# An adaLN transformer layer on one core: expert rows that carry the residual, plain scatters, and pieces of neighbouring batches at other steps

## The chip, the core and the metric

The kernel runs on one core of a Trainium2 chip. A core has a matrix engine (TensorE, PE in the rows; its weight loads are PEld), a vector engine (VectorE, DVE), an activation engine (ScalarE, ACT), GpSimd (POOL), and SyncE (SP), which only issues transfers. Each works through its own queue in order and waits on semaphores. The metric is the device time of one execution in microseconds (us); lower is better.

## The reference

```python
x = L0_attn_x                                   # 16 batches x 512 tokens x 128
mod = (silu(c) @ wmod).reshape(16, 6, 1, 128)   # sa, ca, ga, sb, cb, gb; |ga|, |gb| at least 0.25
h = layernorm(x) * (1 + ca) + sa
x = x + ga * attention(h)        # 16 heads of 8; q and k RMS-normed, weights qn_w, kn_w; softmax; Wo
h = layernorm(x) * (1 + cb) + sb
shared = (silu(h @ shared_gate_w) * (h @ shared_up_w)) @ shared_down_w     # inner size 256
logits = h @ gate_w                                                        # 32 experts
e, score = argmax(logits), sigmoid(max(logits))
routed = (silu(h * score @ routed_gate_w[e]) * (h * score @ routed_up_w[e])) @ routed_down_w[e]
return x + gb * (shared + routed)
```

Every token (8192 in all) goes to one expert, chosen by argmax. All inputs and outputs are float32.

## The kernel before

The kernel is written engine by engine: each engine has one function, in which the instructions stand in the order of its queue, with semaphore waits written by hand. Nothing is scheduled by a compiler. It has three parts.

**The attention batches.** A loop over the 16 batches, unrolled (`attend`). In PE's queue a batch is 32 steps (`PAIRS`), numbered s. Step s computes the scores of two heads for 128 keys (`scores`, L1220) into one of two PSUM tiles `sc`. ACT takes their exponentials (`exps`, L551) into `arena`; a score pair must wait until the exponentials two steps before it have freed the PSUM tile. Every odd step also multiplies the values of a group of four heads (`values`, L1231), two steps behind the exponentials. Between these, pieces of the *next* batch (`nxt`: transposes of h into `ps_a`, whose copy is `hT`; the q, k, v projection, L1165; the transposes of the stacked q and k, L1181, whose copies into `arena` are DVE's L762) and pieces of the *previous* batch (`prev`: output projection, L1253, transposes of its h, `tT`; logits, L1265; shared gate/up products in four steps, L1292 and L1293; counts of the routing, L1275 to L1278; shared down products, L1300) stand at fixed steps. Constants such as `FFN_SLOTS`, `STACK_SLOTS`, `LOGIT_SLOTS` and `PROJECT_SLOTS` name the steps; ACT uses the same numbers. `transpose_o` (L1239) and `normalise` (L789, L791) finish a group of four heads; `evacuate` is ACT's copy between them. DVE has its own order of the same pieces in its `attend`: `c_residual` (L803 and following), the inverse root of the RMS norm (`a_inverse_rms`, twelve dependent operations), `c_route` (argmax), `c_find_place` (L858 to L872, the row of each token in its expert's region), the four `c_ffn_act` (L878, L881, on the one PSUM bank `ps_a`), `a_stack_low` (L755, the low halves of the split q and k), `c_shared` (L886, L889, the shared part added to `z`, which holds x of all batches).

**The routing.** POOL makes for each token a row of 260 words (h times score, the gate gb, the token's number; the product is L480) and scatters the four tiles of a batch to the experts' regions in DRAM (`c_scatter`, L488, an indirect transfer of 128 rows). SP stores each batch's `z` to the output. After the last batch DVE and PE make a table: for each tile of 128 rows its first row and its expert. As an expert's number of tokens is no multiple of 128, 128 rows of padding are written behind each region's last token, 32 stores in all, issued by SP, ACT and POOL (`pad_regions`, L330) once the counts are known. SP loads no tile before they have landed.

**The experts.** A loop of rounds of eight tiles (`later_rounds`). SP loads a tile's rows (L413), PE transposes them (L1390), multiplies gate and up (L1404), transposes the activation (L1411) and multiplies down (L1418). DVE makes the activation (L1081, L1085), a copy (L1091) and the product with the gate (`m_scale`, L1098, into `o_tok`, four buffers). POOL scatters the tile *onto* the output, adding to it (L521, `compute_op=ALU.add`).

Of the kernel before, what the change touches and what calls it, by code (L numbers as in the profile page):

```python
# [29 lines left out]
ALU = mybir.AluOpType  # L30
# [19 lines left out]
ROW = 2 * D + 4  # L50
ROW_ID = 2 * D
# [34 lines left out]
def layer(nc, x, Wq, Wk, Wv, Wo, qn_w, kn_w, gate_w, sg_w, su_w, sd_w, rg_w, ru_w, rd_w, c, wmod, out):  # L86
    ctx = ExitStack()
    with ctx:
# [3 lines left out]
        def sem(name):  # L92
# [30 lines left out]
        first_tile = sb("first_tile", [1, E])  # L123
# [3 lines left out]
        pad_rows = sb("pad_rows", [128, ROW])  # L127
# [44 lines left out]
        tmp_c = sb("tmp_c", [128, T, D])  # L172
        stats_c = sb("stats_c", [128, T, 6])
# [19 lines left out]
        e_cnt = sb("e_cnt", [E, 1])  # L193
        e_cnt_i = sb("e_cnt_i", [E, 1], I32)
        e_tiles_i = sb("e_tiles_i", [E, 1], I32)
        e_tiles = sb("e_tiles", [E, 1])
        e_end = sb("e_end", [E, 1])
        past = sb("past", [E, TABLE])
        t_nth = sb("t_nth", [1, TABLE])
        t_pair = sb("t_pair", [1, TABLE])  # L200
        t_pair_i = sb("t_pair_i", [1, TABLE], I32)
        t_odd = sb("t_odd", [1, TABLE])
        t_step_rows = sb("t_step_rows", [1, TABLE])
        t_row = sb("t_row", [1, TABLE])
        t_exp = sb("t_exp", [1, TABLE])
# [3 lines left out]
        pad_at = sb("pad_at", [1, E])  # L209
        pad_at_i = sb("pad_at_i", [1, E], I32)  # L210
# [6 lines left out]
        mx = [stack_words[:, i * ROW:(i + 1) * ROW] for i in range(R - 1)] + [hT[:, 0:ROW]]  # L217
# [19 lines left out]
        wT_ps, wT_done, cmax_step, dummy_out = map(sem, ("wT_ps", "wT_done", "cmax_step", "dummy_out"))  # L237
# [28 lines left out]
        CONSTANTS = 15  # L266
# [57 lines left out]
        def pad_regions(eng, experts, done):  # L324

            with eng.Fori(experts[0] // PADS, experts[1] // PADS) as i:
                _, ats = nc.values_load_multi_w_load_instructions(pad_at_i[0:1, bass.ds(i * PADS, PADS)], engines=(eng.engine,),
                                                                  min_val=0, max_val=ALL_ROWS)
                for at in ats:
                    eng.dma_start(rows_dram[bass.ds(at, 128), :], pad_rows[:, :]).then_inc(done, 16)  # L330

# [7 lines left out]
        def _(sp):  # L339
# [29 lines left out]
            def store_z(b):  # L369

                sp.wait_ge(c_z, b.at(2, 2))
                alone(sp)
                sp.dma_start(out[row_of(b)].rearrange("o (t p) d -> p (o t) d", p=128), z[:, tiles_of(b), :]).then_inc(z_out, 16)

            def attend(b, p, later, first):
                if later > 1:
                    load_mod_a(b.plus(2))
                load_mod_c(b)
                if first:
                    sp.dma_start(wgu[:, :, 0:I], rg_w.rearrange("e h i -> h e i")).then_inc(exp_w_in, 16)  # L380
                    sp.dma_start(wgu[:, :, I:], ru_w.rearrange("e h i -> h e i")).then_inc(exp_w_in, 16)
                if not first:
                    store_z(b.plus(-1))

# [19 lines left out]
            sp.wait_ge(pad_out, 16 * PAD_POOL[0])  # L404
            sp.wait_ge(pad_out_pool, 16 * (E - PAD_POOL[0]))
            sp.wait_ge(c_scat, 16 * T * NB)
            sp.wait_ge(dummy_out, 16)
# [9 lines left out]
            store_z(Step(NB - 1))  # L417
# [8 lines left out]
        def _(pool):  # L426
# [5 lines left out]
            pl.memset(pad_rows[:, :], 0.0).then_inc(pool_start, 1)  # L432
# [5 lines left out]
            pl.iota(first_row[:, :], [[CAP, E // 2], [CAP - 1, 2]], 0, 0, allow_small_or_imprecise_dtypes=True).then_inc(pool_const, 1)  # L438
            pl.iota(direction[:, :], [[0, E // 2], [-2, 2]], 1, 0, allow_small_or_imprecise_dtypes=True).then_inc(pool_const, 1)
            pl.iota(first_tile[:, :], [[CAP, E // 2], [CAP - 128, 2]], 0, 0, allow_small_or_imprecise_dtypes=True).then_inc(pool_const, 1)  # L440
# [28 lines left out]
            def c_make_rows(b):  # L469
# [4 lines left out]
                pl.tensor_copy(rows[:, :, D:2 * D], mod_c[:, 3:4, :].to_broadcast([128, T, D])).then_inc(c_rows, 1)  # L474
# [993 lines left out]
```

## Time and profile before

| | |
|---|---|
| runs: median (lowest to highest) | 987.08 us (986.96 to 987.70) |
| the profiled execution: own time, span | 988.72 us, 986.9 us |
| mean granted TensorE clock | 0.956 of full |
| busy share of the span: PE, ACT, DVE, POOL | 88%, 67%, 67%, 27% |

A busy share is a mean over stages of different kinds, so a stretch has to be read by itself. In the rows, out<-in are the program's names without buffer numbers; a bracket at the end is the time the engine stood idle before the instruction, and what ended that wait.

### The profile page before, as it was taken

How to read it: one execution, taken by the hardware profiler on the slowest of the kernel's cores; microseconds unless marked ns; L12 is line 12 of the kernel's file. 1: busy time of each engine (PE TensorE's matmuls, PEld its weight loads, DVE VectorE, ACT ScalarE, POOL GpSimd, SP SyncE). 2: the span in 40 equal slices, each digit the busy share in tenths (PEclk: the TensorE clock that was granted, in tenths of full speed). 3: DMA queues.
4: the chain of work that ended last, by engine and by line, in shares of the span. 5: the costliest groups of instructions: out<-in, count | busy, mean ns of one | idle time of the engine just before them, and what ended most of it. 6: DMA issues, size and time to landing. Idle time of an engine off the chain costs nothing.

```text
span 986.9 us, 19692 instructions
## 1 busy us (share of the span) xinstructions
PE 865.6 (88%) x5894; PEld 391.7 (40%) x5895; DVE 657.2 (67%) x2196; ACT 663.0 (67%) x1044; POOL 271.0 (27%) x306
## 2 busy tenths in 40 slices
PE   3789999999999999999999999999999666999993
PEld 1223434343433333334334343434333243666662
DVE  8445868676776768585858686867655444777772
ACT  1487787878787878787878778787878402444440
POOL 1000202020202121221203020202021231888886
PEclk8589999999999999999999999999999957999996
DMA  3860011010101010101010000101010564566652
GB/s 112 267 206 7 23 29 39 12 46 5 50 1 50 1 50 2 50 6 45 17 34 23 29 23 28 40 11 45 2 45 1 178 194 117 102 105 103 102 99 30
DMA packets 58098, 57.43 MB, mean 58 GB/s; under 512 B 7632, under 2 KB 49632, under 8 KB 58000
## 3 DMA queue, kind: packets, MB, share of 16 engines
q1 hardware_dynamic: 41648, 40.78, 14.6%
q0 software_dynamic: 15024, 13.94, 7.6%
q10 hardware_dynamic: 1328, 1.47, 0.5%
q8 instruction: 53, 0.87, 0.4%
q14 instruction: 45, 0.37, 0.1%
HBM read 34.80 MB, written 22.40 MB: 58 GB/s over the span
## 4 chain that ended last, share of the span: by engine, by line
PE 60%; DVE 16%; issue 10%; ACT 9%; DMA 2%; SPq 2%; POOL 0%; DVEq 0%; ACTq 0%; POOLq 0%
PE pv L1231 16%; PE sc L1220 9%; PE sc L1404 7%; ACT arena L551 6%; PE ps_a L1165 5%; PE ps_c L1300 3%; PE ps_a L1181 3%; PE ps_c L1253 2%; DVE ffn_t L878 2%; PE pv L1411 2%; PE ps_a L1418 2%; PE ps_c L1418 1%; PE pv L1239 1%; PE ps_c L1265 1%; DVE ffn_h L881 1%
## 5 line engine op out<-in xcount | busy, mean ns | idle before, releaser
L551 ACT ACTIVATE arena<-sc 128x1024 f32<-128x1024 f32 x512 | 508.4, 1030 | 126.5 <-PE sc L1220 126.4
L1231 PE MATMUL pv<-arena,vx 128*16 128x512 f32 x2048 | 272.7, 604 | 0.8 <-ACT arena L551 0.8
L1220 PE MATMUL sc<-arena 32*128 32x512 f16 x1024 | 182.2, 388 | 21.5 <-ACT arena L551 15.9
L521 POOL DMA_INDIRECT out<-o_tok,m_id x80 | 123.6, 1544 | 48.0 <-DVE o_tok L1098 32.0
L1220 PEld LDWEIGHTS sc<-arena 32*128 32x128 f16 x1024 | 44.7, 91 | 224.5 <-issue 100.3
L465 POOL TENSOR_SCALAR rstd_c<-mv_c 128x4 f32<-128x4 f32 x16 | 4.9, 308 | 337.4 <-DVE mv_c L814 337.4
L1404 PE MATMUL sc<-wgu,qk_sq 128*128 x160 | 87.6, 630 | 0.0
L488 POOL DMA_INDIRECT expert_rows<-rows,place_i x64 | 65.3, 1021 | 46.3 <-DVE place_i L872 31.7
L633 ACT ACTIVATE qk<-sc 128x256 f32<-128x256 f32 x80 | 30.7, 384 | 53.5 <-PE sc L1404 33.8
L709 DVE TENSOR_TENSOR qk<-ps_a,wn_all 128x256 f32<-128x256 f32 x61 | 25.6, 420 | 57.7 <-ACT qk_sq L556 57.7
L1165 PE MATMUL ps_a<-wT,hT 128*128 128x384 f32 x122 | 57.1, 551 | 7.5 <-DVE hT L704 7.5
L762 DVE COPY arena<-ps_a 128x1024 f16<-128x1024 f16 x46 | 31.7, 689 | 44.8 <-PE ps_a L1181 44.8
L477 POOL TENSOR_SCALAR score<-score 128x4 f32<-128x4 f32 x16 | 3.1, 192 | 195.7 <-ACT score L580 195.7
L1292 PE MATMUL ps_a<-tT,sg_sb 128*128 128x256 f32 x128 | 46.5, 446 | 11.7 <-DVE ffn_h L881 11.7
L1231 PEld LDWEIGHTS pv<-arena,vx 128*16 128x16 f32 x2048 | 33.5, 94 | 57.6 <-issue 48.0
L1181 PE MATMUL ps_a<-ident_h,stack 128*128 128x128 f16 x368 | 29.2, 224 | 19.4 <-DVE stack L755 11.1
L1091 DVE COPY qk_sq<-pv 128x256 f32<-128x256 f32 x80 | 33.9, 424 | 17.4 <-PE pv L1411 15.2
L878 DVE SCALAR_TENSOR_TENSOR ffn_t<-ffn_t,ps_a 128x256 f32<-128x256 f32 x64 | 26.6, 416 | 24.1 <-ACT ffn_t L584 23.8
L584 ACT ACTIVATE ffn_t<-ps_a 128x256 f32<-128x256 f32 x64 | 24.6, 384 | 25.8 <-PE ps_a L1293 21.0
L789 DVE RECIPROCAL rec<-pv 128x16 f32<-128x16 f32 x64 | 16.0, 250 | 38.5 <-PE pv L1239 38.5
L556 ACT ACTIVATE qk_sq<-ps_a 128x256 f32<-128x256 f32 x61 | 23.7, 389 | 26.4 <-PE ps_a L1165 26.3
L1081 DVE SCALAR_TENSOR_TENSOR qk<-qk,sc 128x256 f32<-128x256 f32 x80 | 33.0, 412 | 12.8 <-ACT qk L633 10.2
(211 smaller groups left out, 1396.4 us busy)
## 6 DMA issues: line engine op xcount, KB each, us to landing
stack<-expert_rows SPq DMA_DIRECT2D x71, 130.0 KB, 2.1
mod_c<-mod_rows SPq DMA_DIRECT2D x16, 256.0 KB, 3.3
wgu<-in_L_ffn_routed_gate_w SPq DMA_DIRECT2D x1, 4096.0 KB, 16.9
wgu<-in_L_ffn_routed_up_w SPq DMA_DIRECT2D x1, 4096.0 KB, 28.3
out<-z SPq DMA_DIRECT2D x16, 256.0 KB, 3.7
expert_rows<-pad_rows SPq DMA_DIRECT2D x16, 130.0 KB, 4.0
mod_a<-mod_rows SPq DMA_DIRECT2D x15, 128.0 KB, 2.9
hT<-expert_rows SPq DMA_DIRECT2D x10, 130.0 KB
```

The source lines that it names most:

```text
L488: pl.indirect_dma_start(rows_dram, bass.IndirectOffsetOnAxis(place_i[:, t:t + 1].bitcast(U32), 0), rows[:, t, :], None, bounds_check=ALL_R ...
L521: pl.indirect_dma_start(out_rows, bass.IndirectOffsetOnAxis(m_id[r][:, :].bitcast(U32), 0), m_y[r % RY], None, bounds_check=TOKENS - 1, oo ...
L551: nc.scalar.activation(probs[s % NP], sc[s % 2][:, :], ACT.Exp, scale=c_reg).then_inc(exp_done, 1)
L878: v.scalar_tensor_tensor(ffn_t[:, j % 2, :], ffn_t[:, j % 2, :], 1.0, ps_a[:, 0:N // 2], ALU.add, ALU.mult)\
L1081: v.scalar_tensor_tensor(m_t[r % 2][:, :], m_t[r % 2][:, :], 1.0, sc[r % 2][:, 0:I], ALU.add, ALU.mult)\
L1091: v.tensor_copy(m_hT[r % 2][:, :], pv[1][:, 0:I]).then_inc(m_hT_sb, 1)
L1165: te.matmul(banks[t % len(banks)][:, 0:3 * D], hT[:, t * 128:(t + 1) * 128], wT[:, 0:3, :].rearrange("p w d -> p (w d)"), start=True, stop ...
L1181: last = te.transpose(ps[:, side, g, :], stack[:, side, t, g * HG:(g + 1) * HG, :] .rearrange("p h c -> p (h c)"), ident_h[:, :])
L1220: last = te.matmul(sc[s % 2][:, n * N:(n + 1) * N], qks[p][q, 1, g, t * 128:(t + 1) * 128], qks[p][q, 0, g, :], start=True, stop=True)
L1231: last = te.matmul(pv[g % 2][32 * j:32 * j + 16, :], vx[p][:, t, g * HG + j, :], probs[(2 * u + j // 2) % NP][:, j % 2 * N:(j % 2 + 1) * N ...
L1292: te.matmul(ps_a[:, 0:N // 2], sg_sb[:, k * 128:(k + 1) * 128], tokens, start=True, stop=True)
L1404: te.matmul(sc[r % 2][:, 0:2 * I], m_xT[r % 2][:, :], wgu[:, expert(r), :].rearrange("p o i -> p (o i)"), start=True, stop=True).then_inc( ...
```

## The change

**The row carries the residual.** A row becomes 388 words: h times score, the gate, z (x after attention plus the gated shared part), the token's number. `c_shared` writes z into the row and not back to `z`, so the scatter of a batch waits for it. In the experts DVE multiplies by the gate and then adds z from the row; POOL scatters without adding. SP's stores of z to the output are gone.

**Overlapping last tiles.** An expert's last tile is not padded behind; it begins so that it ends with the region's last token, and overlaps the tile before. Rows that the tile before has done are dropped: the table gets, per lane and tile, a number (`skipped`) that ACT adds to the token's number, which puts the row out of bounds. Only an expert with under 128 tokens reaches into padding, which now lies ahead of each region and is written once, early, by two big stores and a small one in SP's queue. The 32 stores by count are gone; the table is computed differently.

**The last batch.** Its four gate/up products go to four PSUM banks, none waiting for the activation before; its down products, sums and scatters go tile by tile.

**Order within a batch.** The constants of steps change, logits are spread, the counts are made with 5 products instead of 14, and DVE's and POOL's orders are new.

```diff
-ROW = 2 * D + 4
-ROW_ID = 2 * D
+ROW = 3 * D + 4
+ROW_GATE, ROW_Z, ROW_ID = D, 2 * D, 3 * D
...
-        FFN_SLOTS = (18, 20, 22, 24)
-        STACK_SLOTS = (26, 27, 28, 29)
-        LOGIT_SLOTS = (17, 18)
-        PROJECT_SLOTS = (2, 4, 6, 9)
-        KEYS_SLOTS = (20, 22)
+        A_TRANSPOSE_SLOT = 2
+        PROJECT_SLOTS = (4, 6, 8, 10)
+        KEYS_SLOTS = (19, 21)
+        STACK_SLOTS = (26, 27, 28, 30)
+        EVACUATE_SLOTS = (11, 17, 28, 34)
+        OUT_SLOTS = (14, 20, 30, 36)
...
+        LOGIT_SLOTS = (17, 17, 19, 20)
+        COUNT_SLOT, SIGMOID_SLOT = 21, 23
+        FFN_SLOTS = (17, 20, 22, 24)
+        DOWN_SLOTS = (28, 28, 28, 28)
...
+        FFN_BANKS = (sc[0][:, 0:N], sc[0][:, N:], sc[1][:, 0:N], sc[1][:, N:])
...
+            regions = rows_dram[0:ALL_ROWS, :].rearrange("(q r) c -> r q c", r=CAP)
+            sp.wait_ge(pool_const, CONSTANTS)
+            for at in (0, CAP - 128):
+                sp.dma_start(regions[at:at + 128, :, :], pad_rows.unsqueeze(1).to_broadcast([128, E // 2, ROW])).then_inc(pad_out, 16)
...
-            sp.wait_ge(t_step, PAD_STEP)
-            pad_regions(sp, PAD_SP, pad_out)
...
+                if b.add < NB - 1:
+                    pool.wait_ge(c_z, b.at(2, 2))
                 alone(pool)
                 for t in range(T):
+                    if b.add == NB - 1:
+                        pool.wait_ge(z_last, t + 1)
...
-                    c_scatter(prev)
                 if later > 1:
                     a_rstd_h(b.plus(2))
+                if not first:
+                    c_scatter(prev)
...
-                                      m_y[r % RY], None, bounds_check=TOKENS - 1, oob_is_err=False, compute_op=ALU.add)\
+                                      m_y[r % RY], None, bounds_check=TOKENS - 1, oob_is_err=False)\
...
-                v.tensor_tensor(z[:, tiles_of(b), :], z[:, tiles_of(b), :], tmp_c[:, :, :], ALU.add).then_inc(c_z, 1)
+                need(dve, c_scat, b.at(16 * T, 0))
+                v.tensor_tensor(rows[:, :, ROW_Z:ROW_Z + D], z[:, tiles_of(b), :], tmp_c[:, :, :], ALU.add).then_inc(c_z, 1)
...
-                v.tensor_tensor(m_y[r % RY], m_y_bank[r % 2][:, 0:D], mx[r][:, D:2 * D], ALU.mult).then_inc(m_y_sb, 1)
+                v.tensor_tensor(m_y[r % RY], m_y_bank[r % 2][:, 0:D], mx[r][:, ROW_GATE:ROW_GATE + D], ALU.mult)\
+                    .then_inc(m_y_mul, 1)
+                dve.wait_ge(m_y_mul, t.at(1, 1))
+                v.tensor_tensor(m_y[r % RY], m_y[r % RY], mx[r][:, ROW_Z:ROW_Z + D], ALU.add).then_inc(m_y_sb, 1)
```

PE's queue in a full batch, steps 16 to 19, before (L1220 are scores, L1231 values, L1265 logits, L1292 and L1293 the shared gate and up products):

```order
L1220 MATMUL sc<-arena 128x512 x4
L1265 MATMUL ps_c<-gate_sb,tT 128x32
L1231 MATMUL pv<-arena,vx 16x512 x4
L1265 MATMUL ps_c<-gate_sb,tT 128x32
L1220 MATMUL sc<-arena 128x512 x2
L1265 MATMUL ps_c<-gate_sb,tT 128x32 x2
L1292 MATMUL ps_a<-tT,sg_sb 128x256
L1293 MATMUL ps_a<-tT,su_sb 128x256
```

The same place now (the same operations in the same order are L1244, L1255, L1289, L1319 and L1320):

```order
L1244 MATMUL sc<-arena 128x512 x4
L1255 MATMUL pv<-arena,vx 16x512 x4
L1289 MATMUL ps_c<-gate_sb,tT 128x32 x2
L1319 MATMUL ps_a<-tT,sg_sb 128x256
L1320 MATMUL ps_a<-tT,su_sb 128x256
L1244 MATMUL sc<-arena 128x512 x4
L1255 MATMUL pv<-arena,vx 16x512 x4
L1289 MATMUL ps_c<-gate_sb,tT 128x32
```

The first logits moved behind the values group, and the first gate/up products stand one step earlier, ahead of the other two logits.

PE's queue, steps 26 to 29, before (L1181 are the stack transposes, L1300 the shared down products, L1239 the transposes of a finished head group):

```order
L1181 MATMUL ps_a<-ident_h,stack 128x128 x8
L1220 MATMUL sc<-arena 128x512 x2
L1231 MATMUL pv<-arena,vx 16x512 x4
L1300 MATMUL ps_c<-sd_sb,ffn_h 128x128 x8
L1181 MATMUL ps_a<-ident_h,stack 128x128 x8
L1220 MATMUL sc<-arena 128x512 x2
L1181 MATMUL ps_a<-ident_h,stack 128x128 x8
L1239 MATMUL pv<-ident,oT 128x128 x4
L1220 MATMUL sc<-arena 128x512 x2
L1231 MATMUL pv<-arena,vx 16x512 x4
L1181 MATMUL ps_c<-ident_h,stack 128x128 x8
```

The same place now, to step 30 (stack transposes L1205, down products L1328, head group L1263):

```order
L1205 MATMUL ps_a<-ident_h,stack 128x128 x8
L1244 MATMUL sc<-arena 128x512 x2
L1255 MATMUL pv<-arena,vx 16x512 x4
L1205 MATMUL ps_a<-ident_h,stack 128x128 x8
L1244 MATMUL sc<-arena 128x512 x2
L1328 MATMUL ps_c<-sd_sb,ffn_h 128x128 x8
L1205 MATMUL ps_a<-ident_h,stack 128x128 x8
L1244 MATMUL sc<-arena 128x512 x2
L1255 MATMUL pv<-arena,vx 16x512 x4
L1244 MATMUL sc<-arena 128x512 x2
L1205 MATMUL ps_c<-ident_h,stack 128x128 x8
L1263 MATMUL pv<-ident,oT 128x128 x4
```

The down products moved one step later and stand between the second and the third stack transpose; the fourth and the head group's transposes stand at step 30.

DVE's queue in a full batch, from the end of the place arithmetic (L872), before (L789 and L791 are a normalise, L878 and L881 a feed-forward activation, L755 the low halves):

```order
L872 CAST place_i<-place_f 128x4
L789 RECIPROCAL rec<-pv 128x16
L791 TENSOR_TENSOR o_tok<-pv,rec 128x4x32
L878 SCALAR_TENSOR_TENSOR ffn_t<-ffn_t,ps_a 128x256
L881 SCALAR_TENSOR_TENSOR ffn_h<-ffn_t,ps_a 128x256
L755 TENSOR_TENSOR stack<-qk,stack 128x16x8 x8
L878 SCALAR_TENSOR_TENSOR ffn_t<-ffn_t,ps_a 128x256
L881 SCALAR_TENSOR_TENSOR ffn_h<-ffn_t,ps_a 128x256
L762 COPY arena<-ps_a 128x8x128
```

The same place now (L871 is the place, L786 and L788 the normalise, L752 the low halves, L759 the stack copy):

```order
L871 CAST place_i<-place_f 128x4
L878 SCALAR_TENSOR_TENSOR ffn_t<-ffn_t,ps_a 128x256
L881 SCALAR_TENSOR_TENSOR ffn_h<-ffn_t,ps_a 128x256
L752 TENSOR_TENSOR stack<-qk,stack 128x16x8 x8
L878 SCALAR_TENSOR_TENSOR ffn_t<-ffn_t,ps_a 128x256
L881 SCALAR_TENSOR_TENSOR ffn_h<-ffn_t,ps_a 128x256
L786 RECIPROCAL rec<-pv 128x16
L788 TENSOR_TENSOR o_tok<-pv,rec 128x4x32
L759 COPY arena<-ps_a 128x8x128
```

The normalise moved from ahead of the third activation to behind the fourth. Likewise the normalise of the batch's first head group, which stood ahead of the inverse root, now stands behind it.

## Rows read from the trace of the kernel before

**Rows 1.** Busy time by stretch: stretch, length, engines (instructions), PEclk, DMA share, GB/s.
```profile
32.00:79.19 47.19, 40.30 (x241) 10.74 (x242) 21.59 (x75) 34.08 (x43) 3.40 (x5) 0.78 0.64 202
79.19:735.84 656.65, 610.29 (x4509) 251.95 (x4510) 460.81 (x1583) 524.02 (x701) 120.38 (x166) 1.00 0.09 27
...
790.60:821.58 30.98, 15.31 (x65) 10.87 (x65) 12.81 (x55) 1.74 (x5) 9.79 (x15) 0.56 0.64 181
821.58:986.90 165.32, 144.75 (x721) 93.63 (x721) 113.36 (x320) 61.58 (x241) 123.56 (x80) 0.93 0.54 91
```

**Rows 2.** PE groups over one batch's length (390.00:436.89): count | busy, mean ns | idle ahead.
```profile
L1231 PE MATMUL pv<-arena,vx 128*16 128x512 f32 x132 | 17.5, 597 | 0.0
L1220 PE MATMUL sc<-arena 32*128 32x512 f16 x64 | 11.3, 384 | 1.2 <-ACT arena L551 0.9
L1165 PE MATMUL ps_a<-wT,hT 128*128 128x384 f32 x8 | 3.7, 538 | 0.5 <-DVE hT L704 0.5
L1292 PE MATMUL ps_a<-tT,sg_sb 128*128 128x256 f32 x8 | 2.8, 428 | 0.6 <-DVE ffn_h L881 0.6
...
L1300 PE MATMUL ps_c<-sd_sb,ffn_h 128*128 128x128 f32 x16 | 2.1, 281 | 0.0
L1181 PE MATMUL ps_a<-ident_h,stack 128*128 128x128 f16 x24 | 1.8, 219 | 0.6 <-DVE arena L762 0.6
L1265 PE MATMUL ps_c<-gate_sb,tT 128*128 128x32 f32 x8 | 1.4, 284 | 0.3 <-ACT tT L569 0.3
```

**Rows 3.** Timeline of PE, second score pair of batch 8: start us, duration, operation [idle before].
```profile
408.23 0.39 PE L1220 MATMUL sc<-arena 32*128 32x512 f16 x2 [0.43 <-ACT arena L551]
```

**Rows 4.** Timeline of POOL: a scatter of expert rows, first and eightieth output scatter.
```profile
444.24 0.97 POOL L488 DMA_INDIRECT expert_rows<-rows,place_i  x1 [0.30 <-issue]
...
833.10 1.64 POOL L521 DMA_INDIRECT out<-o_tok,m_id  x1 [23.77 <-DVE o_tok L1098]
...
979.29 1.54 POOL L521 DMA_INDIRECT out<-o_tok,m_id  x1 [0.31 <-issue]
```

**Rows 5.** Timeline of PE in the experts: down products of tiles 13 and 21.
```profile
853.32 0.61 PE L1418 MATMUL ps_c<-arena,qk_sq 128*128 x4
...
867.10 0.61 PE L1418 MATMUL ps_c<-arena,qk_sq 128*128 x4
```

**Rows 6.** Timelines of DVE and POOL: one batch; the last row after the last batch.
```profile
420.43 0.69 DVE L803 TENSOR_TENSOR tmp_c<-ps_c,mod_c 128x512 f32<-128x512 f32 x1 [1.44 <-PE ps_c L1253]
...
438.58 1.04 POOL L480 TENSOR_TENSOR rows<-h_c,score 128x512 f32<-128x512 f32 x1
438.89 0.88 DVE L862 TENSOR_TENSOR place<-place,first_row 128x128 f32<-128x128 f32 x1
...
443.97 0.42 DVE L881 SCALAR_TENSOR_TENSOR ffn_h<-ffn_t,ps_a 128x256 f32<-128x256 f32 x1
...
796.81 0.28 DVE L862 TENSOR_TENSOR place<-place,first_row 128x128 f32<-128x128 f32 x1
```

**Rows 7.** Timeline, SP's queue (SPq) and PE: x load, pad stores, tile loads, first tile.
```profile
19.42 0.87 SPq L367 DMA_DIRECT2D z<-in_L_attn_x  x1
...
800.78 16.51 SPq L330 DMA_DIRECT2D expert_rows<-pad_rows  x16
...
819.47 3.63 SPq L413 DMA_DIRECT2D stack<-expert_rows  x5
...
821.58 0.47 PE L1390 MATMUL pv<-ident,stack 128*128 128x128 f32 x1 [7.05 <-DMA stack<-expert_rows]
```

**Rows 8.** Transfers by issue: engine, operation, count, median us from issue to landing.
```profile
expert_rows<-rows,place_i POOLq DMA_INDIRECT x64, 2.6
```

**Rows 9.** Timeline of DVE in the experts, one tile.
```profile
833.23 0.42 DVE L1091 COPY qk_sq<-pv 128x256 f32<-128x256 f32 x1 [0.23 <-PE pv L1411]
833.57 0.28 DVE L1098 TENSOR_TENSOR o_tok<-ps_c,stack 128x128 f32<-128x128 f32 x1
...
834.87 0.42 DVE L1091 COPY qk_sq<-pv 128x256 f32<-128x256 f32 x1 [0.23 <-PE pv L1411]
```

More of the change, by code:

```diff
@@ L638, in m_copy_id @@
                     act.wait_ge(m_out[r % RY], out_count(t.plus(-RY)))
+                if t.reg is None and t.add == 0:
+                    act.wait_ge(t_skip, 6)
                 alone(act)
-                nc.scalar.copy(m_id[r][:, :], mx[r][:, ROW_ID:ROW_ID + 1].bitcast(I32)).then_inc(m_id_ready, 1)
+                k = slice(t.add, t.add + 1) if t.reg is None else bass.ds(t.at(1, 0), 1)
+                nc.scalar.activation(m_id[r][:, :], mx[r][:, ROW_ID:ROW_ID + 1].bitcast(I32), ACT.Identity, bias=skipped[:, k])                    .then_inc(m_id_ready, 1)
             def tile(t, r):
@@ L963, in attend @@
                 if later:
+                    a_copy_qkv(nxt, q, 0)
                     a_copy_qkv(nxt, q, 1)
+                if not first:
+                    c_copy_oT(prev)
+                if later:
                     a_copy_qkv(nxt, q, 2)
                 if not first:
-                    c_copy_oT(prev)
-                if not first:
                     c_residual(prev)
-                    c_center(prev)
                 if later:
@@ L973, in attend @@
                 if not first:
-                    c_modulate(prev)
-                normalise(b, 0)
+                    c_center(prev)
                 if later:
                     a_sum_squares(nxt)
+                if not first:
+                    c_modulate(prev)
+                if later:
                     a_inverse_rms(nxt)
+                normalise(b, 0)
+                if first:
+                    table_constants()
+                    dve.wait_ge(x_rest, 16)
+                if later:
                     a_normed(nxt)
@@ L985, in attend @@
                 if not first:
+                    c_route(prev)
                     c_ffn_act(prev, 1)
                     c_find_place(prev)
-                normalise(b, 1)
-                if not first:
                     c_ffn_act(prev, 2)
@@ L994, in attend @@
                     c_ffn_act(prev, 3)
+                normalise(b, 1)
                 if later:
                     a_copy_stack(nxt, q, 0)
-                if first:
-                    dve.wait_ge(x_rest, 16)
                 if later > 1:
@@ L1002, in attend @@
                     a_copy_stack(nxt, q, 1)
+                if later > 1:
+                    a_center(b.plus(2))
                 if not first:
@@ L1006, in attend @@
                     a_copy_stack(nxt, q, 2)
-                if later > 1:
-                    a_center(b.plus(2))
-                if later:
                     a_copy_stack(nxt, q, 3)
-                normalise(b, 2)
                 if later > 1:
@@ L1015, in attend @@
                     slow_shift(nxt, q)
+                normalise(b, 2)
             batches(attend)
@@ L1074, in _ @@
[L1074 to L1076 removed]
+            v.tensor_copy(e_end[:, :], pv[0][0:E, 0:1]).then_inc(t_step, 1)
+            v.tensor_tensor(e_start[:, :], pv[0][0:E, 0:1], e_tiles[:, :], ALU.subtract).then_inc(t_step, 1)
+            v.tensor_scalar(t_last_round[:, :], pv[0][0:1, 128:129], -1.0, None, ALU.add).then_inc(t_step, 1)
+            dve.wait_ge(t_step, 6)
+            v.tensor_scalar(at_row[:, :], tile_iota[:, :], e_start[:, :], 128.0, ALU.subtract, ALU.mult).then_inc(t_step, 1)
@@ L1316, in attend @@
                     scores(b, p, s)
-                    if not first and s in LOGIT_SLOTS:
-                        c_logit(prev, 2 * LOGIT_SLOTS.index(s))
                     if s % 2 and s > 1:
@@ L1415, in m_downs @@
                 pe.wait_ge(m_hT_sb, t.at(1, 1))
-                need(pe, m_y_sb, t.at(1, -1))
+                need(pe, m_y_mul, t.at(1, -1))
+                if t.reg is None and t.add == 1:
+                    pe.wait_ge(t_skip, 6)
                 for k in range(IK):
```

316 lines of the change are left out of this document (162 added, 154 removed).

## The prediction

> **What bounds the kernel now.** I read the stretches first [rows 1]. The fourteen batches 1 to 14 take 656.65 us, 46.90 each, with PE busy 93% at full clock, ACT 80% and DVE 70%: PE's queue sets their pace. The last two stretches are of another kind. Between the last batch's logits (790.60) and the first expert tile (821.58) no engine is busy half of the time and PE's mean clock is 0.56. In the expert stage PE is busy 88%, POOL 75%.
>
> Then PE's instructions of one batch, grouped [rows 2]. The idle column adds to 3.2 us: 1.2 ahead of scores (0.9 of it until an exp ended), 0.5 for hT, 0.6 for the previous batch's feed-forward product, 0.6 for a stack copy, 0.3 for tT. These five waits are all that moving pieces can win in a batch. Nearly half of the first is one place, score pairs 0 and 1 of a batch: 0.43 in [rows 3] and 0.22 one pair earlier.
>
> In the expert stage POOL's scatters start at 833.10 and the eightieth at 979.29 [rows 4]: 79 steps of 1.85 us, which is one scatter's 1.54 and the 0.30 that POOL needs between two. PE by itself needs less: eight tiles from 853.32 to 867.10 are 1.72 each [rows 5]. So POOL, not PE, paces the experts, although its busy share is lower.
>
> **The batches, piece by piece.** All pieces stay; PE's order among the 32 steps changes.
> - hT (0.5): its projection now stands two steps behind the transposes: a score pair, a values group and a pair (0.39, 1.05 less overlap, 0.39) cover the copy. Gone.
> - tT (0.3): the first logits stood directly behind score pair 17, now behind the values group. Gone.
> - feed-forward (0.6): in DVE's queue the third activation stood behind the place arithmetic and a normalise. The normalise goes behind the fourth activation (0.5 earlier). The place arithmetic held an add of 0.88 us that takes 0.28 elsewhere; 0.88 fell together with POOL's 1.04 us row product [rows 6], which the later sigmoid now moves on. So the activation comes 1.1 earlier against 0.6 needed. Gone.
> - stack copy (0.6): the third stack transpose now follows the shared down product (2.1 us [rows 2]) instead of one score pair. Gone.
> - scores: the long step 27 (values, down product, a stack transpose) held back the next pairs, whence the burst of exps at the batch's start. It is split over steps 27 and 28. I count the 0.65 at pairs 0 and 1 as gone and leave the other 0.55, since one oT copy still stands between exps at step 11.
>
> Together 2.65. What comes new: DVE now runs without a pause from the residual to the fourth activation. Before, this stretch took 420.43 to 444.39 with the pauses in it, 24.0 us [rows 6]; without the normalise, the 0.6 of the add and 0.9 of waiting it is 22.0. PE reaches the output projection about 1.0 earlier in the batch than before (the 0.65 and the 0.5, less small change), and needs that activation at the first stack transpose. The row product now meets the low-half subtractions (two SBUF inputs, like the add): another 0.6 on DVE. I get waits of 0.25 there, 0.1 at the third feed-forward step, and 0.2 for three places where DVE is ready only 0 to 0.4 ahead of PE (h's transpose, the counts, values behind the first normalise). Fourteen count products become five, 128 or fewer columns each: 0.1. Net 2.65 - 0.55 + 0.1 = 2.2 a batch, **14 x 2.2 = 30.8**. Bounds: only hT, tT and the counts, 0.9 a batch or 12.6; every wait gone, nothing new, 3.3 or 46.
>
> The Trainium skill, GPSIMD Engine Reference, Specifications, says that GpSimd's SBUF interfaces are shared with VectorE and name as contending the DVE instructions with two SBUF inputs. The add's 0.88 against 0.28 agrees with it; by the rule every such subtraction beside POOL's product is a victim, which the 0.6 above already prices.
>
> Batch 0 (47.19 us, mean clock 0.78 [rows 1]) keeps its work. Two pad stores of 3.2 MB each now stand in SP's queue behind the x load, ahead of the modulation rows of batch 2. The x load (3.7 MB) is issued at 19.42 [rows 7]; it and the pads, 10.1 MB, take 50 to 56 us at batch 0's 202 GB/s or at the 181 of the stretch in which pads are written now [rows 1], and so land at 70 to 76. The first who waits for what is behind them works at the end of batch 0 (79). I count 0, bounds -3 to +3. Seven tiny table constants (about 2 us) delay DVE in batch 0 only; they are in that range. The last batch loses the tT and feed-forward waits too: 1, bounds 0 to 2.
>
> **Between batches and experts.** Before, of the 32 pad stores SP issues 16 from 800.78 to 817.29 (ACT and POOL the others); its first row load comes at 819.47 and its data start PE at 821.58 [rows 7]: 31.0 after the logits at 790.61. The pads go. What is late next: four gate/up steps back to back, each two products like L1292's 0.7 [rows 2], 1.1 with their overlap at full clock and twice that at half (this stretch's mean is 0.56), then the last activation, near 802.3; down products 2.1 to 4 us in four parts, near 805; the new table, eleven dependent DVE operations of 0.15 to 0.4 and two rounds over PE, near 809. Beside it the last batch's four scatters each wait for its tile's sum, near 804 to 808 at 1.27 apart [rows 4], and land 2.6 after their issue or later [rows 8], near 811. The load follows, and 2.1 later (819.47 to 821.58) PE starts: 813.9. **Gain 7.5**; bounds 5 (low clock throughout) and 9.5.
>
> **Experts.** The scatter no longer accumulates. The nearest row is the plain scatter of expert rows, 0.97 plus 0.30 [rows 4]: 1.27 a tile, though it moves other row lengths; the accumulate's 1.54 is the other bound. DVE gets a second operation per tile, adding the row's residual. Its present cycle is 1.64 from 833.23 to 834.87, of which 0.23 idle, so 1.41 of work [rows 9]; an operation of that shape takes 0.28, and waiting on its predecessor makes it about 0.33: 1.74, level with PE's 1.72. I take 1.76: 79 x (1.85 - 1.76) = 7.1, less 0.3 for the first tile, plus 0.57 for the shorter last scatter: **gain 7.4**. Bounds: PE alone, 10.5; the add at 0.88, below. Loads of 194 KB instead of 130 KB have eight buffers and stay hidden; the id copy with a bias is a small ACT operation on an engine busy 37%. The z stores leave SP's queue, where nobody waited for them.
>
> Sum: 30.8 + 1 + 7.5 + 7.4 = 46.7. The profiled execution took 988.72, 1.64 more than the median of the runs; the gain is taken from the median: 987.08 - 46.7 = **940**.
>
> **Rivals.**
> - *DVE paces the batch.* The unbroken stretch has no slack; each microsecond on it is one of period. If POOL's work hits three two-input operations (0.6 each) instead of one, the period is 45.9, the gain 14 x 1.0: 957. For it: the 0.88. Against: DVE is busy only 70% [rows 1]. Chance 0.2.
> - *The add meets POOL's scatters.* It has two SBUF inputs, like the operation that took 0.88 beside POOL's product [rows 6]. At that price DVE needs 2.34 a tile, 79 x 0.49 = 39 more than before: 986, no change. Against it: building a scatter is not the row product, and no row shows DVE slowed by one. Chance 0.03; a milder form (1.85 a tile, 947) 0.1. The page of the Trainium skill named above speaks for it.
> - *Slower.* Normalise of head group 0 moves behind the inverse root, and values of the third group wait for its bank. By my step-by-step count of the new order it is ready 0.4 ahead of PE. If DVE comes there 3.9 later (the row product's effect on six operations), PE stands 3.5 in each batch; the batches become 14 x 1.3 longer, the other gains of 16 are eaten: 989. It decides from 3.4 on. Nothing in [rows 2] shows a wait for that bank today. Chance 0.04.
> - *Better.* PE keeps full clock into the expert stage and all of the 3.2 goes: 925. Chance 0.08.
>
> The forecast has 0.55. **Range 926 to 962**; the likeliest case's own is 931 to 949. Faster by over 0.2% (what a measurement of this kernel tells from no change): 0.94; within: 0.02; slower: 0.04.
>
> **What would show it.** Batches of 44.3 to 45.2 us; no PE wait for hT, tT or the arena copy inside a batch, small ones for ffn_h and stack; first expert transpose some 23 us after the last logits; POOL's scatters no longer back to back, DVE busy over 90% in the experts. Wrong would be: batches above 46, out scatters still of 1.5 us, the added sum above 0.5 us, or a stall at batch 1's residual for the pads.

## The result and the profile after

The changed kernel takes 924.68 us (median of 4 runs, 920.96 to 926.26), against 987.39 before: a ratio of 0.9357 (95% interval 0.9328 to 0.9387). Forecast were 940 and a range from 926 to 962; the time lies 1.3 us under the range. The profiled execution took 926.26 (span 924.5), 62.5 less than that of before, where the forecast has 46.7.

The same five stretches as in [rows 1], cut at the same events, with batch 15 up to the last logits as a row of its own (columns as there):

```profile
31.83:76.13 44.30, 38.83 (x240) 10.65 (x241) 22.26 (x82) 34.62 (x43) 2.62 (x4) 0.85 1.08 326
76.13:682.22 606.09, 599.01 (x4386) 250.68 (x4383) 453.86 (x1583) 522.22 (x701) 120.22 (x164) 1.00 0.10 30
682.22:734.68 52.46, 42.05 (x301) 16.94 (x297) 22.73 (x80) 35.99 (x45) 11.69 (x16) 0.93 0.31 95
734.68:757.52 22.84, 13.64 (x58) 11.23 (x59) 12.71 (x59) 1.63 (x5) 5.37 (x7) 0.65 0.32 100
757.52:924.50 166.98, 147.73 (x721) 93.92 (x721) 131.28 (x400) 66.74 (x241) 78.60 (x80) 0.95 0.44 119
```

| stretch | before | after | gain | forecast |
|---|---|---|---|---|
| batch 0 | 47.19 | 44.30 | 2.9 | 0 (-3 to 3) |
| batches 1 to 14 | 656.65 | 606.09 | 50.6 | 30.8 (12.6 to 46) |
| batch 15 to the last logits | 54.76 | 52.46 | 2.3 | 1 (0 to 2) |
| to the first expert tile | 30.98 | 22.84 | 8.1 | 7.5 (5 to 9.5) |
| experts | 165.32 | 166.98 | -1.7 | 7.4 (below 0 to 10.5) |

So the sum is 16 us off and no more because two misses of opposite sign cancel in part: the batches gave 20 us more than forecast, the experts lost 1.7 where 7.4 was forecast.

In the batches, PE's groups over one batch's length (390.81:434.02), columns as in [rows 2]:

```profile
L1244 PE MATMUL sc<-arena 32*128 32x512 f16 x64 | 11.3, 385 | 0.0
L1189 PE MATMUL ps_a<-wT,hT 128*128 128x384 f32 x8 | 3.7, 539 | 0.0
L1319 PE MATMUL ps_a<-tT,sg_sb 128*128 128x256 f32 x8 | 2.8, 426 | 0.0
L1205 PE MATMUL ps_a<-ident_h,stack 128*128 128x128 f16 x24 | 1.8, 219 | 0.4 <-DVE ffn_h L881 0.4
L1289 PE MATMUL ps_c<-gate_sb,tT 128*128 128x32 f32 x8 | 1.4, 284 | 0.0
```

Of the five waits of before one is left, 0.4 ahead of the first stack transpose. A batch, taken from one residual product of DVE to the next, now lasts 43.22 us:

```profile
88.32 0.68 DVE L802 TENSOR_TENSOR tmp_c<-ps_c,mod_c 128x512 f32<-128x512 f32 x1
131.54 0.68 DVE L802 TENSOR_TENSOR tmp_c<-ps_c,mod_c 128x512 f32<-128x512 f32 x1
```

In the experts the scatters are short, as forecast, and no longer back to back: POOL stands idle ahead of them, 57.2 us in all where DVE's add ended last (37 of the 80) and 27.6 where the profile names nothing (42). But the first and the eightieth are 146.78 apart, 1.858 a tile, where [rows 4] have 1.850. POOL's timeline:

```profile
768.69 0.99 POOL L516 DMA_INDIRECT out<-o_tok,m_id  x1 [15.94 <-DVE o_tok L1122]
...
915.47 0.98 POOL L516 DMA_INDIRECT out<-o_tok,m_id  x1 [0.31 <-DMA out<-o_tok,m_id]
```

### The profile page after: what moved, and what is told of

Its sections match the earlier page's. It is cut to its first block, busy times and chain, and to the rows that moved or that the text cites. A ratio compares the mean times of both kernels' runs of the same rounds, so it can differ in the third digit from the quotient of the medians.

```text
span 924.5 us, 19322 instructions
## 1 busy us (share of the span) xinstructions
PE 853.2 (92%) x5753; PEld 390.6 (42%) x5754; DVE 668.3 (72%) x2287; ACT 665.8 (72%) x1044; POOL 223.1 (24%) x297
## 4 chain that ended last, share of the span: by engine, by line
PE 75%; DVE 15%; issue 5%; ACT 2%; DMA 2%; SPq 1%; POOL 0%; DVEq 0%; POOLq 0%; ACTq 0%
PE pv L1255 21%; PE sc L1244 13%; PE sc L1432 8%; PE ps_a L1189 5%; DVE stack L752 4%; PE ps_c L1328 3%; PE pv L1263 3%; PE ps_a L1205 3%; PE ps_a L1319 2%; PE ps_a L1320 2%; PE ps_c L1289 2%; PE pv L1439 2%; PE ps_c L1448 2%; PE ps_a L1448 2%; DVE ffn_t L878 2%
## 5 line engine op out<-in xcount | busy, mean ns | idle before, releaser
L1255 PE MATMUL pv<-arena,vx 128*16 128x512 f32 x2048 | 271.8, 603 | 0.3 <-ACT arena L545 0.2
L1244 PE MATMUL sc<-arena 32*128 32x512 f16 x1024 | 182.7, 387 | 5.4 <-ACT arena L545 3.6
L1244 PEld LDWEIGHTS sc<-arena 32*128 32x128 f16 x1024 | 45.6, 91 | 220.4 <-issue 127.6
L516 POOL DMA_INDIRECT out<-o_tok,m_id x80 | 78.6, 982 | 85.1 <-DVE o_tok L1122 57.2
L1255 PEld LDWEIGHTS pv<-arena,vx 128*16 128x16 f32 x2048 | 33.5, 94 | 59.4 <-issue 38.2
L472 POOL TENSOR_SCALAR score<-score 128x4 f32<-128x4 f32 x16 | 5.2, 325 | 221.0 <-ACT score L574 221.0
L622 ACT COPY qk_sq<-pv 128x128 f32<-128x128 f32 x81 | 21.4, 265 | 35.3 <-PE pv L1418 29.7
L786 DVE RECIPROCAL rec<-pv 128x16 f32<-128x16 f32 x64 | 16.1, 252 | 40.4 <-PE pv L1263 40.4
L1205 PE MATMUL ps_a<-ident_h,stack 128*128 128x128 f16 x368 | 29.0, 223 | 17.4 <-DVE stack L752 11.1
L752 DVE TENSOR_TENSOR stack<-qk,stack 128x128 f16<-128x128 f32 x128 | 39.0, 375 | 3.8 <-ACT stack L557 3.8
L1319 PE MATMUL ps_a<-tT,sg_sb 128*128 128x256 f32 x120 | 41.3, 426 | 0.2
L1439 PEld LDWEIGHTS pv<-ident,qk 128*128 128x128 f32 x160 | 22.4, 141 | 43.8 <-issue 41.4
L1263 PE MATMUL pv<-ident,oT 128*128 128x128 f32 x256 | 39.6, 277 | 0.7 <-ACT oT L569 0.7
L1112 DVE COPY qk_sq<-pv 128x256 f32<-128x256 f32 x80 | 33.8, 422 | 8.0 <-PE pv L1439 7.0
```

The source lines that it names most:

```text
L516: pl.indirect_dma_start(out_rows, bass.IndirectOffsetOnAxis(m_id[r][:, :].bitcast(U32), 0), m_y[r % RY], None, bounds_check=TOKENS - 1, oo ...
L752: last = v.tensor_tensor(stack[:, side, t, :, k * DH:(k + 1) * DH], heads_of(t, side), stack[:, side, t, :, 0:DH], ALU.subtract)
L1205: last = te.transpose(ps[:, side, g, :], stack[:, side, t, g * HG:(g + 1) * HG, :] .rearrange("p h c -> p (h c)"), ident_h[:, :])
L1244: last = te.matmul(sc[s % 2][:, n * N:(n + 1) * N], qks[p][q, 1, g, t * 128:(t + 1) * 128], qks[p][q, 0, g, :], start=True, stop=True)
L1255: last = te.matmul(pv[g % 2][32 * j:32 * j + 16, :], vx[p][:, t, g * HG + j, :], probs[(2 * u + j // 2) % NP][:, j % 2 * N:(j % 2 + 1) * N ...
L1263: last = te.transpose(pv[g % 2][:, t * 128:(t + 1) * 128], oT[g % 2][:, t * 128:(t + 1) * 128], ident[:, :])
```

## The experiments

Each is the changed kernel with one edit; 5 and 11 are experiment 1 with one more. Times of single runs are given as such. A batch is the median distance of neighbouring residual products in the profile (46.89 before); it is 43.22 in each of the four kernels with the same batch (the changed kernel, 1, 2 and 11).

**1. Product and add ahead of the copy (DVE, experts).**

```diff
+                if not (first and r < 4):
+                    m_scale(t.plus(-4), (r - 4) % R)
                 if not (first and r < 2):
                     m_copy_hT(t.plus(-2), (r - 2) % R)
-                if not (first and r < 4):
-                    m_scale(t.plus(-4), (r - 4) % R)
```

> In the experts DVE does gate product and residual add of tile t-4 ahead of the copy of tile t-2 instead of behind it; nothing else changes. Theory A (a loop): gate/up of a tile on PE, transpose of an activation, DVE's copy, product, add, the next activation, gate/up two tiles later; product and add stand in it with 0.34 + 0.32 us. With them out, PE's own 1.64 a tile and 0.5 a round turn set the pace: rounds of 13.6 to 13.8 instead of 14.6 us, 8 to 10 us less in all, 914 to 917, and out scatters 1.70 to 1.74 apart. Theory B (PE itself needs 1.83 a tile in the long run, the 1.72 was PE catching up): no change, 921 to 926, scatters 1.85 apart.

Measured: 912.97 (910.54 to 915.12), ratio to the kernel before 0.9264 (0.9239 to 0.9288). The experts take 156.06, 10.9 less; scatters are 1.734 apart. Theory A. PE's input transposes of one round of eight tiles:

```profile
795.27 0.32 PE L1418 MATMUL pv<-ident,stack 128*128 128x128 f32 x1 [0.25 <-issue]
797.14 0.27 PE L1418 MATMUL pv<-ident,stack 128*128 128x128 f32 x1
798.77 0.27 PE L1418 MATMUL pv<-ident,stack 128*128 128x128 f32 x1
...
808.99 0.32 PE L1418 MATMUL pv<-ident,stack 128*128 128x128 f32 x1 [0.24 <-issue]
```

13.72 for the round, 1.72 a tile: what [rows 5] showed is PE's own pace. In the changed kernel a round like this takes 14.5. The loop that held it is read from the waits in the program and from the changed kernel's timelines, PE first, then DVE, over one turn:

```profile
809.07 1.12 PE L1432 MATMUL sc<-wgu,qk_sq 128*128 x2
810.02 0.38 PE L1439 MATMUL pv<-ident,qk 128*128 128x128 f32 x2
...
812.53 1.02 PE L1432 MATMUL sc<-wgu,qk_sq 128*128 x2
```

```profile
810.44 0.42 DVE L1112 COPY qk_sq<-pv 128x256 f32<-128x256 f32 x1 [0.17 <-issue]
810.78 0.28 DVE L1119 TENSOR_TENSOR o_tok<-ps_c,vx 128x128 f32<-128x128 f32 x1
811.10 0.29 DVE L1122 TENSOR_TENSOR o_tok<-o_tok,vx 128x128 f32<-128x128 f32 x1
811.31 0.41 DVE L1102 SCALAR_TENSOR_TENSOR qk<-qk,sc 128x256 f32<-128x256 f32 x1
811.76 0.42 DVE L1106 SCALAR_TENSOR_TENSOR qk<-qk,sc 128x256 f32<-128x256 f32 x1
```

The copy L1112 needs the transposes L1439, which stand behind gate/up at 809.07. Product, add and activation follow the copy; the activation's end (812.18) frees the bank for the gate/up at 812.53: 3.46 us for two tiles. In this round the other pairs, away from the round's turn, take 3.45 to 3.57; in experiment 1 nearly every pair takes 3.27:

```profile
800.51 1.02 PE L1432 MATMUL sc<-wgu,qk_sq 128*128 x2
...
803.78 1.02 PE L1432 MATMUL sc<-wgu,qk_sq 128*128 x2
```

No wait of PE is listed in this turn, and on DVE only the 0.17. So the rows alone do not show the loop; what shows it is that taking work out of it brings PE's pace back (here and in experiment 2).

**2. The residual add left out.**

```diff
-                dve.wait_ge(m_y_mul, t.at(1, 1))
-                v.tensor_tensor(m_y[r % RY], m_y[r % RY], mx[r][:, ROW_Z:ROW_Z + D], ALU.add).then_inc(m_y_sb, 1)
```

> The residual add of the experts is left out (the output lacks it); DVE's order stays. Theory A (the loop): the loop is 0.32 us shorter for two tiles, 1.52 a tile, so PE sets the pace: 8 to 10 us less, 914 to 917. Theory B (PE): no change, 921 to 926. Theory C (not the order but DVE's work of 1.74 a tile is the limit): as theory A here, but then the kernel with the changed order gains nothing.

914.49 (913.98 to 915.34), scatters 1.763 apart. With experiment 1, which does all of DVE's work and is no slower, this leaves theory A alone: not the amount of work on DVE, but its place in the loop. That the scatters are 0.03 further apart than in experiment 1, with less work on DVE, fits it: the gate product still stands in the loop here.

**3. Steps and DVE's order put back.** The slot constants, PE's `attend` and DVE's `attend` of before.

> The steps of PE and ACT and the order of DVE in a batch are put back; the long rows, the plain scatters, the early pads, the five count products, the four banks of the last batch and POOL's order stay. Theory A (the order is the whole gain of the batches): a batch is 46.7 us again, 14 x 3.5 = 49 us and 2 to 3 in batch 0 back, 972 to 977. Theory B (a part comes from what leaves the queues: the stores of z, nine count products, the place of POOL's scatters): batches of 45.0 to 46.0, 950 to 965. Experts and the stretch ahead of them as in the changed kernel (167 and 23).

977.79 (977.27 to 980.75); a batch is 46.88, and PE's waits in one (300:346.88) are those of [rows 2] to 0.1:

```profile
L1242 PE MATMUL sc<-arena 32*128 32x512 f16 x64 | 11.3, 384 | 1.2 <-ACT arena L545 0.9
L1187 PE MATMUL ps_a<-wT,hT 128*128 128x384 f32 x8 | 3.6, 538 | 0.5 <-DVE hT L701 0.5
L1317 PE MATMUL ps_a<-tT,sg_sb 128*128 128x256 f32 x8 | 2.8, 428 | 0.7 <-DVE ffn_h L881 0.6
...
L1203 PE MATMUL ps_a<-ident_h,stack 128*128 128x128 f16 x24 | 1.8, 219 | 0.6 <-DVE arena L759 0.6
L1287 PE MATMUL ps_c<-gate_sb,tT 128*128 128x32 f32 x8 | 1.4, 284 | 0.3 <-ACT tT L563 0.3
```

Theory A: the order is the whole gain of the batches. Rows, pads, counts and scatters give none of it under the old order.

**4. Only DVE's order put back.** DVE's `attend` of before under the new steps.

> Only DVE's order in a batch is put back; the steps of PE and ACT stay new. Theory A (each of the forecast's five waits has the cause it was given: the normalise ahead of the third activation, and the row product on the place arithmetic, make the wait of 0.6): the wait for the activations comes back, 0.5 to 0.8 us a batch, the other waits stay gone: 931 to 937. Theory B (DVE's order carries most of the gain, as its stretch from the residual to the fourth activation has no slack): 1.5 us a batch or more, over 945. Theory C (the steps alone do it): within 3 us of 925.

985.99 (978.44 to 990.25), no faster than before (0.9998, 0.9973 to 1.0023); a batch is 47.85 in the mean. It is over the bound of theory B, but far beyond what any theory had: without DVE's order the whole 3.67 a batch goes and 1 us more, so the new steps alone lose. PE's groups with a wait over 390:438:

```profile
L1317 PE MATMUL ps_a<-tT,sg_sb 128*128 128x256 f32 x8 | 2.8, 428 | 0.9 <-DVE ffn_h L881 0.9
L1203 PE MATMUL ps_a<-ident_h,stack 128*128 128x128 f16 x24 | 1.8, 219 | 0.6 <-DVE ffn_h L881 0.6
L1275 PE MATMUL ps_c<-wT,tT 128*128 128x128 f32 x8 | 1.2, 288 | 1.8 <-DVE tT L795 1.8
```

The output projection (step 8) waits 1.8 for a copy that the old order puts behind the third copy of q, k, v, whose product now stands at step 8 as well. The reverse, old steps under the new order of DVE, wasn't tried: by the two queues' orders PE's second projection at step 4 would wait for a copy that DVE has behind a normalise, and that for transposes behind the projection.

**5. A later row product, on top of experiment 1.**

```diff
-        COUNT_SLOT, SIGMOID_SLOT = 21, 23
+        COUNT_SLOT, SIGMOID_SLOT = 21, 25
```

> The kernel with product and add ahead of the copy (first experiment), and ACT's sigmoid of the routing two steps later (25 instead of 23), so that POOL's row product starts some 2.7 us later in a batch. Theory A: DVE's low-half subtraction that starts beside the product is held until the product ends (its longest takes 1.13 us, the median 0.28; the eight took 1.70 us before the change, 2.54 now); without it the fourth activation comes 0.84 us earlier and PE's last wait of a batch, 0.41 us ahead of the first stack transpose, goes: batches of 42.9 us, 5 to 6 us less in all than the first experiment, about 907. Theory B (the activation is late for another reason, or the product finds another victim that PE waits for): batches of 43.3, about 913.

907.59 (904.07 to 908.80), ratio to before 0.9204 (0.9182 to 0.9227), the fastest version here; a batch is 42.75, and no group of PE shows a wait. Theory A: it was the held subtraction. In the changed kernel POOL's product and the eight low halves on DVE:

```profile
411.14 1.08 POOL L475 TENSOR_TENSOR rows<-h_c,score 128x512 f32<-128x512 f32 x1
```

```profile
410.04 2.54 DVE L752 TENSOR_TENSOR stack<-qk,stack 128x128 f16<-128x128 f32 x8
```

and in experiment 5, where the product has moved behind them:

```profile
402.70 1.70 DVE L752 TENSOR_TENSOR stack<-qk,stack 128x128 f16<-128x128 f32 x8
```

**6. The long step back.**

```diff
-        STACK_SLOTS = (26, 27, 28, 30)
+        STACK_SLOTS = (26, 27, 28, 29)
-        DOWN_SLOTS = (28, 28, 28, 28)
+        DOWN_SLOTS = (27, 27, 27, 27)
```

> The changed kernel with the down products back at step 27 and the fourth stack transpose back at 29. Theory A (as forecast): the wait for the stack copy (0.6) and the two waits for exps at the batch's start (0.65) come back, 1.2 us a batch: 44.5. Theory B (this step is behind all waits for exps, short ones that the idle column leaves out included): 45.2 to 46. Theory C (DVE's order has given them slack): 43.3 to 43.6.

936.72 (one run); a batch is 43.97, 0.75 more. The stack wait is back, the waits for exps are not, so half of theory A holds:

```profile
L1205 PE MATMUL ps_a<-ident_h,stack 128*128 128x128 f16 x24 | 1.8, 218 | 1.0 <-DVE arena L759 0.6 <-DVE ffn_h L881 0.4
```

**7. hT one step ahead.**

```diff
-        A_TRANSPOSE_SLOT = 2
+        A_TRANSPOSE_SLOT = 3
```

> The changed kernel with the transposes of h one step ahead of the first projection, as before, and not two (step 3 instead of 2). Theory A (as forecast): a wait of 0.5 us for hT in each batch, 43.8. Theory B (what PE loses there it gets back at its next wait, the 0.41 ahead of the stack transpose): 43.3 to 43.5.

940.85 (one run); a batch is 44.34, 1.12 more, and neither theory has that. The wait for hT comes back at its size (0.5), and another beside it. PE's timeline around steps 2 and 3:

```profile
433.54 0.39 PE L1244 MATMUL sc<-arena 32*128 32x512 f16 x2
434.46 0.39 PE L1244 MATMUL sc<-arena 32*128 32x512 f16 x2 [0.53 <-ACT arena L545]
434.77 1.05 PE L1255 MATMUL pv<-arena,vx 128*16 128x512 f32 x8
435.76 0.66 PE L1180 MATMUL ps_a<-ident,h_a 128*128 128x128 f32 x4
```

Score pairs 2 and 3 now follow each other with nothing between them, and the second waits for ACT. At step 2, which has no values, the transposes had filled that wait; at step 3 they stand behind values.

**8. Normalise ahead of the third activation.** `normalise(b, 1)` moved back ahead of `c_ffn_act(prev, 2)`.

> The changed kernel with DVE's normalise of the second head group back ahead of the third activation. Theory A (as forecast): activations 0.5 us later; as DVE has no pause between the residual and the fourth activation now, the wait ahead of the first stack transpose goes from 0.41 to 0.9 us: 43.8. Theory B (DVE takes the time back before, in a pause): 43.3.

929.03 (one run); a batch is 43.50, 0.28 more, about half of theory A. The wait ahead of the first stack transpose grows from 0.4 to 0.6.

**9. Finished groups two steps behind.**

```diff
-        EVACUATE_SLOTS = (11, 17, 28, 34)
-        OUT_SLOTS = (14, 20, 30, 36)
+        EVACUATE_SLOTS = (10, 18, 26, 34)
+        OUT_SLOTS = (12, 20, 28, 36)
```

> The changed kernel with ACT's copies and PE's transposes of finished head groups back at their steps (copies 10, 18, 26; transposes 12, 20, 28: two steps behind, not three). Theory A (the waits for exps that the forecast left in place came from here): 0.3 to 0.6 us a batch back, 43.6 to 43.9. Theory B (these steps do nothing by themselves): 43.3.

934.08 (one run); a batch is 44.15, 0.93 more. It is more than theory A, and with other waits (values for a normalise, transposes of h):

```profile
L1255 PE MATMUL pv<-arena,vx 128*16 128x512 f32 x136 | 17.9, 597 | 0.4 <-DVE o_tok L788 0.4
L1283 PE MATMUL ps_c<-ident,h_c 128*128 128x128 f32 x4 | 0.7, 287 | 0.2 <-DVE h_c L829 0.2
```

**10. Logits close.** `LOGIT_SLOTS` (17, 17, 18, 18), the first of each step ahead of the values; first gate/up step at 18.

> The changed kernel with the first logits back ahead of the values of step 17, the last two at 18, and the first gate/up products at 18. Theory A (as forecast): the wait of 0.3 for tT comes back: 43.6. Theory B (the whole chain of feed-forward steps starts a step later and the last activation with it): more than 0.5 a batch, 43.9 or above. Theory C: 43.3.

939.18 (one run); a batch is 44.15, 0.93 more: theory B by size, though not by its mechanism, as the wait ahead of the first stack transpose stays at 0.4. Listed besides is only the 0.3 for tT. From the start of a score pair to the next start, the pairs of a batch take 0.81 longer than in the changed kernel, and the logits 0.09: more than half of the loss is gaps too short for the rows to list.

**11. Accumulating scatter, on top of experiment 1** (`compute_op=ALU.add` put back).

> The kernel of the first experiment (product and add ahead of the copy) with an accumulating out scatter, whose output is not the reference's. Theory A (POOL's 1.85 a tile paced the kernel before, and nothing of the new order helps against it): scatters back to back, 1.84 to 1.85 apart, experts 9 us longer than in the first experiment, 920 to 923. Theory B (an engine other than POOL set the 1.85 before): 911 to 915.

921.34 (one run), scatters 1.863 apart and back to back. Theory A: at 1.55 and 0.30 between two POOL sets the pace again.

```profile
795.04 1.55 POOL L516 DMA_INDIRECT out<-o_tok,m_id  x1 [0.30 <-DVE o_tok L1122]
796.90 1.55 POOL L516 DMA_INDIRECT out<-o_tok,m_id  x1 [0.30 <-ACT m_id L637]
```

**12. Sigmoid back at 21.**

> The changed kernel with ACT's sigmoid of the routing back at step 21, so that POOL's row product starts two steps earlier. Theory A (as forecast: the product leaves the place arithmetic and holds it again when put back): 0.6 us later activations, 43.8 us a batch. Theory B (one DVE operation with two SBUF inputs is held until the product ends, wherever it stands; in the changed kernel that is a low-half subtraction, at 0.84): the place arithmetic gets 0.6 and the low halves lose 0.84, so the wait ahead of the first stack transpose shrinks by 0.2 to 0.3: 42.9 to 43.1.

919.20 (one run); a batch is 42.80 (seven of thirteen) to 42.98 with one at 43.53, 0.3 to 0.4 less than in the changed kernel. Theory B, and a little more. So this part of the change cost about 5 us. The operation that is held here is mostly a cast with one input:

```profile
403.57 1.03 POOL L475 TENSOR_TENSOR rows<-h_c,score 128x512 f32<-128x512 f32 x1
```

```profile
403.91 0.72 DVE L871 CAST place_i<-place_f 128x4 int32<-128x4 f32 x1
```

## Why the prediction missed, point by point

**What bounds the kernel.** PE in the batches, POOL's 1.85 in the experts of before: both hold (experiments 3 and 11).

**The batches: the step that failed.** "These five waits are all that moving pieces can win in a batch", and from it the bound of 46. A batch lost 3.67 us, more than the 3.2 that the idle column lists. That column counts only what lies behind the end of a row, and PE's rows overlap: a score pair's is 0.39 long, but the next instruction can start 0.32 after it. Up to 0.07 of a wait there, and as much behind values (1.05 against 0.98), [rows 1] count as busy. PE's busy time of the fourteen batches fell from 610.29 to 599.01, 0.8 a batch, of which fewer count products are 0.12 (0.44 before, 0.32 now, from start to start; under the old order, in experiment 3, this gave nothing, as the score pairs took 12.55 from start to start and not 12.42). From each start to the next, the score pairs with the waits behind them give 2.51 of the 3.67, the values 0.38, the transposes of finished groups 0.33. Here are two rows of before in which the gap is seen only by the next start, as a bracket stands only from 0.15 on; the values usually take 0.98 to the next instruction (1.18 here), a score pair 0.32 (0.48):

```profile
422.80 1.05 PE L1231 MATMUL pv<-arena,vx 128*16 128x512 f32 x8
423.98 0.39 PE L1220 MATMUL sc<-arena 32*128 32x512 f16 x2
424.46 0.66 PE L1239 MATMUL pv<-ident,oT 128*128 128x128 f32 x4
```

Piece by piece, forecast against what each costs when it alone is put back:

| piece | forecast | put back |
|---|---|---|
| hT | 0.5 | 1.12 (7) |
| tT, with the first gate/up step | 0.3 | 0.93 (10) |
| third activation, by the normalise | 0.6 with the product | 0.28 (8) |
| stack copy and long step | 0.6 + 0.65 | 0.75 (6) |
| finished groups | left out | 0.93 (9) |

They add to 4.0, somewhat above 3.67, as they overlap. Three things went wrong. A listed wait was priced by itself, and the step that makes it made as much again (7) or twice as much again (10) in other waits and short gaps. The waits for exps were put to the long step, which does not bring them back (6); one of them stands where two score pairs follow each other with no piece between (7). The new constants move pieces from odd steps, which have values, to even ones: transposes of h from 1 to 2, a projection from 9 to 10, the last stack transpose from 29 to 30. That the other two moves work in the same way is likely and not shown. And the steps of the finished groups, which the diff shows, were given no term.

**New waits, 0.55 a batch.** One came, at the first stack transpose, where 0.25 was forecast: 0.41. Its cause was named (the row product meets a low-half subtraction) and undersized: 0.84 on DVE, not 0.6. That the later sigmoid helps the place arithmetic was true by its row (the add is 0.28 now), but a loss in the balance: 12 and 5 show that either neighbouring place for it is better.

**Batch 0.** 2.9 can't be put to the change. With the same order in that batch it lasted 44.30 here (mean clock 0.85) and 40.28 in experiment 1 (0.90):

```profile
31.99:72.27 40.28, 35.24 (x241) 9.86 (x242) 22.21 (x82) 34.11 (x43) 2.62 (x4) 0.90 1.08 327
```

Experiments 2, 5 and 10 had 40.73, 40.20 and 44.37. The residual of batch 0 shows no wait for the pads (first L802 row above), as forecast.

**The last batch.** 2.3, forecast 1, above its bound of 2. Experiment 3, which has the four banks but the old order, takes 54.92 there against 54.76 before, so this too is the order.

**The stretch ahead of the experts.** 22.84, forecast 23.3 (813.9 less 790.6): right, in size and by its rows. (31.0 less 23.3 is 7.7; the sum has 7.5.)

**The experts: the other step that failed.** "1.74, level with PE's 1.72. I take 1.76". The prices of scatter (0.98 + 0.30), add (0.29) and PE (1.72) were right. DVE's 1.74 was somewhat high: where it runs without a pause its activations start 1.64 to 1.65 apart, and its busy share of the stage is 79%, not over 90%.

```profile
806.11 0.41 DVE L1102 SCALAR_TENSOR_TENSOR qk<-qk,sc 128x256 f32<-128x256 f32 x1
...
807.76 0.41 DVE L1102 SCALAR_TENSOR_TENSOR qk<-qk,sc 128x256 f32<-128x256 f32 x1
...
809.40 0.41 DVE L1102 SCALAR_TENSOR_TENSOR qk<-qk,sc 128x256 f32<-128x256 f32 x1
```

So neither engine by itself needed more than 1.72, and a tile took 1.86. What failed is setting two engines side by side as if only the slower one counted. They wait for each other twice in a turn, and product and add, put between the copy and the next activation, lengthened that loop to 3.45 to 3.57 for two tiles, over PE's 3.27. The old pace of 1.85 came back by chance, from another cause than POOL. With the order of experiment 1 the term is 9.3 (165.32 less 156.06), near the bound of 10.5 for PE alone.

**Rivals.** "The add meets POOL's scatters" is out: all 80 adds take 0.29 to 0.32 though POOL builds scatters beside them. "DVE paces the batch" is out at its 45.9, but its cause, DVE held by POOL's product, is the 0.41 that was left (5). "Slower" did not come; with the old group steps (9) values do wait 0.4 for a normalise. "Better", 925, met the time by luck, with half of its mechanism: all listed waits but one went, and the experts gained nothing.

## What to carry to other kernels

A wait that the rows list is not the price of the step that makes it: put back one at a time, the pieces here cost from half of the forecast (8) to three times it (10). On an engine that paces a loop, compare the distance from start to start of equal instructions at quiet and at busy places as well. Steps of one engine and the order of another are one change: here the one half that was tried alone lost (4). Before an operation is added to an engine that has time for it, follow the loop it stands in through the other engines; put it where that engine waits anyway.

## What the runs showed of the hardware

In the kernel before, in the changed kernel and in experiment 12, POOL's row product (1.03 to 1.08 us) held one DVE operation until it ended: the add of [rows 6] (0.88 for 0.28, ending at 439.77, the product at 439.62), a low half (1.13 for 0.28), a cast (0.72 for 0.17, ending at 404.63, the product at 404.60). The Trainium skill, SBUF — State Buffer, section "SBUF: two separate sides", says that the pair of ports that the two engines share is held for a whole instruction by whichever starts first, while the other blocks fully. The first two rows agree with it; the cast has one input in SBUF, where the section names two inputs or a 2-port mode, and no run here shows which mode it ran in. In experiment 5 the product held nothing: beside it ran a stack copy out of PSUM (0.69) and two statistics (0.28 each), as long as elsewhere. Building a scatter (0.98) held no add.
